# Scan stage: the routed answers are weighed at the end of ScalarE's work on a sequence, and added one sequence further ahead

## The chip, the cores and the metric

The kernel runs on one core of one Trainium2 chip. The core has five engines that each run their own instructions in order: TensorE (PE, matrix products into PSUM), VectorE (DVE), ScalarE (ACT), GpSimd (POOL) and SyncE (SP, which here only issues transfers). They meet through semaphores: an instruction waits until a counter has reached a value, and everything behind it on its engine waits too. The metric is the device time of the whole kernel in microseconds.

## The reference

The kernel computes two transformer layers on an input of 16 sequences of 512 tokens with 128 channels:

```
x = x + 0.5 * ffn0(layernorm(x));  x = x + attention(layernorm(x));  x = x + 0.5 * ffn0(layernorm(x))
x = x + 0.5 * experts(layernorm(x))
x = x + gla(layernorm(x))
x = x + 0.5 * experts(layernorm(x))
```

The change lies in the stage that computes `gla`, the gated linear attention, which scans over the 512 tokens of each sequence for 16 heads of 8 key and 8 value channels:

```
q = softmax(x @ Wq);  p = softmax(x @ Wf);  k = 1 - p;  v = x @ Wi
S = S * p + k * v;  o = q * S (summed over the key channels);  out = o @ Wo
```

The `experts` stage ahead of it gives each token the sum of two routed experts' answers, each multiplied by a gate `gk`: `h_r = (gk[..., None] * routed_topk).sum(axis=-2)`. These two products and sums are not done in the expert stage but at the start of the scan stage. The expert stage leaves the bare answers in memory, ordered by token.

## The kernel before

The program is a row of stages with a barrier between them; the scan stage (`gla_stage`) is the last but one, behind the first expert stage and ahead of the second. It works on one sequence after the other. In this text sequences are numbered 0 to 15, while the counts in the code often start at 1 (a count of s+3 is sequence s+2). Each engine has its own loop, two sequences to a body, as buffers alternate:

- SP loads the two answers of sequence s into one of two buffers (`answers[:, s % 2]`). The load of s+2 waits until s has been added.
- ACT weighs the answers (`weigh_answers`, L1981 to 1987): eight products of 128x128 by a gate. In this text that is W(s).
- POOL adds both weighed answers to x (`add_answers`, L1914 to 1919): two additions of 128x512. In this text that is A(s).
- The further steps prepare sequence s+1 while sequence s is scanned. DVE takes mean and variance of x (`layer_norm`), POOL raises the variance to the power -0.5 (`inv_std`, L1907), DVE normalises (L2117), PE turns the result (L2022), ACT copies it (L1953), PE makes the logits (L2028) and the values (L2034), DVE their maxima, ACT the exponentials (`softmax`) and the division, PE turns q and p (`turn_qp`, L2039 and L2040), and ACT copies them out (L1971, L1972). Beside that, the differences of v are split in two parts, the high one on ACT (L1980), the low one on POOL (`low_part`, L1911).
- The scan of sequence s has eight inputs (`scan_input`, L2081 and L2082, two matmuls each from the high and the low part), eight scans on DVE (L2168) and eight products by q on POOL (L1933). PE multiplies the products of the sequence before by the output weights (`output`, L2051), and DVE adds that to x (L2145).

The orders matter here. DVE in one sequence s: scans 0 and 1, mean and variance of sequence s+2, scan 2, maxima of s+1, scans 3 to 5, reciprocals and differences of s+1, output of the sequence before, normalising of s+2, scans 6 and 7. PE: scan inputs 0 to 2 of s, turning and logits of s+1, half the output of s-1, scan inputs 3 to 5, values, the other half, scan inputs 6 and 7, `turn_qp`. POOL: A(s+2), products 0 to 2, `inv_std` of s+2, products 3 to 5, `low_part` of s+1, products 6 and 7. ACT: W(s+2), then copy, softmax, values, division, high part and `turn_qp` of s+1. The waits that tie them: A(s) waits for W(s) by the counter `weighed`:

```
pool.wait_ge(weighed, s + 1)
```

and `layer_norm` of a sequence waits for its A by `x_ready`.

Of the kernel before, what the change touches and what calls it, by code (L numbers as in the profile page):

```python
# [20 lines left out]
NB, SEQ, D = 16, 512, 128  # L21
# [1777 lines left out]
def gla_stage(nc, m, name, w, ex):  # L1799
# [9 lines left out]
    DV_BANKS = 4  # L1809
    TERMS = DH + 1  # L1810
    with ExitStack() as ctx:
        def sb(n, shape, dt=F32):
            return ctx.enter_context(nc.sbuf_tensor(f"{name}_{n}", shape, dt))

        def sem(n):
            return ctx.enter_context(nc.semaphore(f"{name}_{n}"))
# [27 lines left out]
        state = [sb(f"state{k}", [P, TERMS, N]) for k in range(2)]  # L1844
# [23 lines left out]
        dv_used = sem("dv_used")  # L1868
        o_used = sem("o_used")
        term_ready = sem("term_ready")  # L1870
# [30 lines left out]
        BODIES = NB // 2  # L1901

        @block.gpsimd
        def _(pool):
            def inv_std(count):
                pool.wait_ge(var_ready, count)
                pool.tensor_tensor(rstd[:, :], var_eps[:, :], m.minus_half[:, 0:NT], ALU.pow).then_inc(rstd_ready, 1)  # L1907

            def low_part(k, count):
                pool.wait_ge(dv_high_ready, count)  # L1910
                pool.tensor_tensor(dv_low[k][:, :], dv[:, :], dv_high[k][:, :].bitcast(F32),  # L1911
                                   ALU.subtract).then_inc(dv_low_ready, 1)

            def add_answers(b, s):  # L1914
                pool.wait_ge(weighed, s + 1)
                x = x_of[:, bass.ds(s * NT + m.first, NT), :]
                pool.tensor_tensor(x, x, answers[:, b, 0, :, :], ALU.add)
                pool.drain()
                pool.tensor_tensor(x, x, answers[:, b, 1, :, :], ALU.add).then_inc(x_ready, 1)

            def sequence(i, k, more):
                for v in range(DH):
                    if v == 6:
                        low_part(1 - k, i * 2 + (k + 2))
                    if v == 0:
                        if more:
                            add_answers(k, i * 2 + (k + 2))
                        else:
                            pool.memset(idle[:, k:k + 1], 0.0).then_inc(x_ready, 1)
                    if v == 3:  # L1930
                        inv_std(i * 2 + (k + 3))
                    pool.wait_ge(dv_used, (i * 2 + k) * TERMS + (DV_BANKS + v + 1))
                    pool.tensor_tensor(state[k][:, v, :], state[k][:, v, :], qT[k][:, :],  # L1933
                                       ALU.mult).then_inc(term_ready, 1)

            add_answers(0, 0)
            inv_std(1)
            pool.memset(state[1][:, :, :], 0.0).then_inc(term_ready, 1)
            add_answers(1, 1)
            inv_std(2)  # L1940
            low_part(0, 1)
            with pool.Fori(0, BODIES - 1) as i:
                for k in range(2):
                    sequence(i, k, True)
            for k in range(2):
                sequence(BODIES - 1, k, False)

        @block.scalar
        def _(act):
            def turn(k, count):  # L1950

                act.wait_ge(xT_psum, count)
                act.activation(xTk[k][:, :], ps_T, ACT.Copy).then_inc(xT_ready, 1)  # L1953

            def softmax(k, count):

                act.wait_ge(nmax_ready, count)
                for j in range(2 * NT):
                    last = act.activation(qf[:, j, :], ps_qf[:, j, :], ACT.Exp, bias=nmax[:, j:j + 1],
                                          accum_out=qfsum[:, j:j + 1])  # L1960
                last.then_inc(qf_exp, 1)

            def divide(count):
                act.wait_ge(inv_ready, count)
                for j in range(2 * NT):
                    last = act.activation(qf[:, j, :], qf[:, j, :], ACT.Copy, scale=qfinv[:, j:j + 1])
                last.then_inc(qf_ready, 1)

            def turn_qp(k, count):
                act.wait_ge(qpT_psum, count)  # L1970
                act.activation(qT[k][:, :], ps_qT, ACT.Copy)  # L1971
                act.activation(pT[k][:, :], ps_pT, ACT.Copy).then_inc(qpT_ready, 1)  # L1972

            def values(k, count, bank):
                act.wait_ge(v_psum, count)
                act.activation(vT[k][:, :], bank, ACT.Copy).then_inc(vT_ready, 1)

            def high_part(k, count):
                act.wait_ge(diff_ready, count)
                act.activation(dv_high[k][:, :], dv[:, :], ACT.Copy).then_inc(dv_high_ready, 1)  # L1980

            def weigh_answers(b, s, uses):
                act.wait_ge(answers_in[b], uses * 32)
                for k in range(2):
                    for t in range(NT):
                        last = act.activation(answers[:, b, k, t:t + 1, :], answers[:, b, k, t:t + 1, :], ACT.Copy,
                                              scale=ex.gk[:, bass.ds(s * NT + t, 1), k])
                last.then_inc(weighed, 1)

            weigh_answers(0, 0, 1)  # L1990
            weigh_answers(1, 1, 1)
            turn(0, 1)
            act.wait_ge(weights_in, N_WEIGHTS)
            act.activation(select[:, :, :], select_raw[:, :, :], ACT.Copy).then_inc(select_ready, 1)
            values(0, 1, m.psum[:, 7, :])
            high_part(0, 1)
            softmax(0, 1)
            divide(1)
            turn_qp(0, 1)
            def sequence(i, k, more):  # L2000
                nxt = i * 2 + (k + 2)
                if more:
                    weigh_answers(k, nxt, i + 2)
                turn(1 - k, nxt)
                softmax(1 - k, nxt)
                values(1 - k, nxt, ps_dv[(k * USES + V_USE) % DV_BANKS])
                divide(nxt)
                high_part(1 - k, nxt)
                turn_qp(1 - k, nxt)

            with act.Fori(0, BODIES - 1) as i:
                for k in range(2):
                    sequence(i, k, True)
            for k in range(2):
                sequence(BODIES - 1, k, False)

        @block.tensor
        def _(pe):
# [288 lines left out]
```

## Time and profile before

| what | value |
|---|---|
| time, median of 3 runs | 2626.99 us (2618.39 to 2627.38) |
| the profiled execution's own time | 2616.45 us |
| its span | 2614.7 us |
| busy share of the span: PE, DVE, ACT, POOL | 81%, 73%, 55%, 49% |
| scan stage, from its first instruction on DVE to the next stage's first on POOL | 1651.27 to 2017.84 us of the span |

The rows below come from one execution. A row of a timeline has the start in us from the span's start, the duration in us of the instructions merged in it, the engine, the line, the operation, output and inputs, the count, and in brackets the idle time of the engine before it and who ended that. A row of the waits has who waited for whom, the sum in us, the number of times and the longest. A row of the windows has the stretch, and for each engine its busy time and count of instructions, then the clock that was granted to TensorE (1.00 is 2.4 GHz, 0.50 is 1.2 GHz).

### The profile page before, as it was taken

The numbers are of one execution on the slowest core, as the hardware profiler recorded it, in microseconds if no ns is written. First come the engines' busy times: TensorE is split into PE (matmuls) and PEld (weight loads), VectorE is DVE, ScalarE is ACT, GpSimd is POOL, SyncE is SP. The second block draws the span as 40 slices with busy tenths as digits, with TensorE's granted clock in tenths as the row PEclk, the third lists the DMA queues.
The fourth block names the chain that finished last, engine by engine and source line by source line (L and its number), as shares of the span: only waits on it lengthen the run. The fifth ranks groups of instructions, "written<-read, shape, count | busy, mean of one in ns | idle before, by whom it ended". The sixth has DMA issues, their size and how long they took to land. (4 is left out here: it accounts for less than half of the span.)

```text
span 2614.7 us, 50653 instructions
## 1 busy us (share of the span) xinstructions
PE 2112.2 (81%) x15620; PEld 1559.3 (60%) x15620; DVE 1906.7 (73%) x5089; ACT 1430.8 (55%) x2918; POOL 1284.8 (49%) x1209
## 2 busy tenths in 40 slices
PE   6668887887888876689979999298997899799990
PEld 5634444444444445567767887177776777678870
DVE  6676666666666666689867777288887898677775
ACT  4305555555555555577756666255453777566660
POOL 2242322322422424538874667377775388746661
PEclk8758999999999998889999999599999899999995
DMA  2021121121121124401135675110101011357657
GB/s 70 18 85 63 63 75 63 62 75 62 62 78 59 65 79 135 157 10 39 46 135 191 237 239 195 57 30 24 31 9 37 9 39 46 131 197 241 233 194 193
DMA packets 146722, 250.55 MB, mean 96 GB/s; under 512 B 20306, under 2 KB 100228, under 8 KB 136031
## 3 DMA queue, kind: packets, MB, share of 16 engines
q1 hardware_dynamic: 128350, 213.90, 24.7%
q0 software_dynamic: 18176, 34.14, 3.9%
q8 instruction: 111, 1.82, 0.3%
q14 instruction: 85, 0.69, 0.1%
HBM read 165.20 MB, written 85.63 MB: 96 GB/s over the span
## 5 line engine op out<-in xcount | busy, mean ns | idle before, releaser
L1043 DVE TENSOR_REDUCE attn_rowmax<-psum 128x1 f32<-128x512 f32 (+3 forms) x748 | 448.6, 635 | 237.7 <-PE psum L848 236.5
L791 ACT ACTIVATE attn_probs<-psum 128x512 f32<-128x512 f32 (+1 forms) x704 | 374.2, 562 | 389.0 <-PE psum L848 381.6
L839 PE MATMUL psum<-attn_qs,attn_ks 51*128 51x512 bf16 (+3 forms) x1024 | 256.1, 316 | 73.4 <-ACT attn_probs L791 68.1
L839 PE MATMUL psum<-attn_ks,attn_qs 48*128 48x512 bf16 (+3 forms) x1088 | 276.1, 324 | 7.5 <-DVE attn_rowmax L1043 5.6
L1361 POOL DMA_INDIRECT experts_answers<-ffn1a_y_rows,ffn1a_out_row x156 | 164.2, 1053 | 113.4 <-ACT ffn1a_y_rows L1431 73.5
L1361 POOL DMA_INDIRECT experts_answers<-ffn1b_y_rows,ffn1b_out_row x156 | 157.0, 1006 | 119.5 <-ACT ffn1b_y_rows L1431 81.7
L848 PE MATMUL psum<-attn_mask_qk 64*128 64x64 bf16 (+2 forms) x1496 | 195.4, 213 | 0.0
L839 PEld LDWEIGHTS psum<-attn_qs,attn_ks 51*128 51x128 bf16 x1024 | 82.5, 98 | 169.4 <-ACT attn_probs L791 101.2
L1729 DVE TENSOR_TENSOR ffn1a_hl<-ffn1a_h,ffn1a_hh 128x1024 fp32r<-128x1024 f32 x142 | 174.0, 1225 | 11.0 <-issue 0.4
L1729 DVE TENSOR_TENSOR ffn1b_hl<-ffn1b_h,ffn1b_hh 128x1024 fp32r<-128x1024 f32 x142 | 174.0, 1225 | 10.9 <-issue 0.4
L848 PE MATMUL psum<-attn_mask_kq 64*128 64x64 bf16 (+2 forms) x1408 | 181.2, 209 | 0.0
L1933 POOL TENSOR_TENSOR gla_state<-gla_state,gla_qT 128x512 f32<-128x512 f32 x128 | 160.8, 1277 | 41.5 <-DVE gla_state L2168 40.9
L1350 POOL DMA_INDIRECT experts_slots<-ffn1b_xs,ffn1b_rows x128 | 153.1, 1196 | 38.5 <-issue 38.5
L1350 POOL DMA_INDIRECT experts_slots<-ffn1a_xs,ffn1a_rows x128 | 152.1, 1188 | 38.3 <-issue 38.3
L955 PE MATMUL psum<-attn_probs,attn_v_aug 128*32 128x512 f32 (+3 forms) x2048 | 151.1, 436 | 13.4 <-ACT attn_probs L791 13.4
L848 PEld LDWEIGHTS psum<-attn_mask_qk 64*128 64x128 bf16 x1496 | 143.4, 101 | 25.2 <-issue 7.7
L2168 DVE TENSOR_TENSOR_SCAN gla_state<-psum,gla_pT 128x512 f32<-128x512 f32 x128 | 148.9, 1203 | 8.9 <-ACT gla_pT L1972 5.8
L693 POOL TENSOR_TENSOR attn_qparts<-attn_q_rot,attn_q_rot_sin 128x512 bf16<-128x512 f32 x18 | 22.8, 1269 | 264.4 <-DVE attn_q_rot_sin L1035 264.4
L848 PEld LDWEIGHTS psum<-attn_mask_kq 64*128 64x128 bf16 x1408 | 129.8, 99 | 35.5 <-issue 1.6
L2051 PEld LDWEIGHTS psum<-gla_w_orep,gla_state 128*128 128x128 f32 x1088 | 130.9, 194 | 13.4 <-issue 7.7
L2051 PE MATMUL psum<-gla_w_orep,gla_state 128*128 128x128 f32 x1088 | 134.1, 277 | 4.1 <-POOL gla_state L1933 4.1
L1727 DVE CAST ffn1b_hh<-ffn1b_h 128x1024 fp32r<-128x1024 f32 x142 | 100.3, 706 | 48.4 <-ACT ffn1b_h L1405 48.2
(424 smaller groups left out, 6292.4 us busy)
## 6 DMA issues: line engine op xcount, KB each, us to landing
ffn1a_w_ring<-experts_packed SPq DMA_DIRECT2D x39, 1026.5 KB, 5.1
ffn1b_w_ring<-experts_packed SPq DMA_DIRECT2D x39, 1026.5 KB, 5.1
attn_qs<-attn_spread SPq DMA_DIRECT2D x72, 192.0 KB
attn_ks<-attn_spread SPq DMA_DIRECT2D x72, 192.0 KB
ffn1a_x_in<-experts_slots SPq DMA_DIRECT2D x39, 264.0 KB, 4.9
ffn1b_x_in<-experts_slots SPq DMA_DIRECT2D x39, 264.0 KB
gla_answers<-experts_answers SPq DMA_DIRECT2D x32, 256.0 KB, 3.0
ffn1b_h<-experts_answers SPq DMA_DIRECT2D x16, 512.0 KB, 5.5
```

The source lines that it names most:

```text
L791: act.activation(probs[:, j % RING, 0:n], ps_exp[j % 2][:, 0:n], ACT.Exp, scale=SCALE).then_inc(exp_ready, 1)
L839: last = pe.matmul(out[:, a * n:(a + 1) * n], stationary[k][r * ROWS:r * ROWS + rows, at, tile_of(w)], moving[k][r * ROWS:r * ROWS + rows, ...
L848: return pe.matmul(tile, table[rows, part, 0:P], along(table[rows, part, P:P + ROWS], 1, len(heads)), start=False, stop=(part == 1))
L955: last = pe.matmul(ps_o[32 * hh:32 * hh + 32, kt * P:N], v_aug[k][:, kt, 4 * g + hh, :], probs[:, l, at:at + n], start=(kt == 0), stop=(kt ...
L1043: dve.tensor_reduce(rowmax[:, NT - 1 - w, h:h + len(heads)], score_bank(n, j)[:, 0:len(heads) * width_of(w)].rearrange("p (a c) -> p a c", ...
L1350: pool.indirect_dma_start(out=ex.slots[:, :], out_offset=bass.IndirectOffsetOnAxis(ap=rows[:, g, k, at:at + 1], axis=0), in_=xs[:, r % XS_ ...
L1361: pool.indirect_dma_start(out=ex.answers[:, :], out_offset=bass.IndirectOffsetOnAxis(ap=out_row[:, j % OUT_RING, t:t + 1], axis=0), in_=y_ ...
L1727: dve.tensor_copy(hh[:, u % 2, cs, :], h[:, u % 2, cs, :])
L1729: dve.tensor_tensor(hl[:, u % 2, cs, :], h[:, u % 2, cs, :], hh[:, u % 2, cs, :].bitcast(F32), ALU.subtract).then_inc(split_ready, 1)
L1933: pool.tensor_tensor(state[k][:, v, :], state[k][:, v, :], qT[k][:, :], ALU.mult).then_inc(term_ready, 1)
L2051: last = pe.matmul(ps_o[:, t, :], state[1 - k][:, v, t * P:(t + 1) * P], w_orep[:, v, :] if v < DH else w_o[:, :], start=(v == 0), stop=(v ...
L2168: dve.tensor_tensor_scan(state[k][:, v, :], bank, pT[k][:, :], 0.0, ALU.add, ALU.mult).then_inc(dv_used, 1)
```

## The change

The call of `weigh_answers` moves from the start of ACT's work on a sequence to its end, and takes the next sequence: at the start of sequence s it weighed s+2, at the end it weighs s+3. W(2) is put ahead of the loop. POOL's `add_answers` stays at the head of a sequence, and takes s+3 where it took s+2; A(2) is put ahead of the loop. The clearing of the second state buffer (L1938 before) moves ahead of A(0). As there is nothing left to weigh from sequence 13 on, the loops on ACT and POOL have 12 sequences and a tail of 4, where it was 14 and 2. PE, DVE and SP are as they were.

```diff
--- before.py
+++ after.py
@@ -1918,32 +1918,33 @@
                 pool.drain()
                 pool.tensor_tensor(x, x, answers[:, b, 1, :, :], ALU.add).then_inc(x_ready, 1)
 
-            def sequence(i, k, more):
+            def sequence(s, k, more):
                 for v in range(DH):
                     if v == 6:
-                        low_part(1 - k, i * 2 + (k + 2))
+                        low_part(1 - k, s + 2)
                     if v == 0:
                         if more:
-                            add_answers(k, i * 2 + (k + 2))
-                        else:
+                            add_answers(1 - k, s + 3)
+                        elif not isinstance(s, int) or s < NB - 1:
                             pool.memset(idle[:, k:k + 1], 0.0).then_inc(x_ready, 1)
                     if v == 3:
-                        inv_std(i * 2 + (k + 3))
-                    pool.wait_ge(dv_used, (i * 2 + k) * TERMS + (DV_BANKS + v + 1))
+                        inv_std(s + 3)
+                    pool.wait_ge(dv_used, s * TERMS + (DV_BANKS + v + 1))
                     pool.tensor_tensor(state[k][:, v, :], state[k][:, v, :], qT[k][:, :],
                                        ALU.mult).then_inc(term_ready, 1)
 
+            pool.memset(state[1][:, :, :], 0.0).then_inc(term_ready, 1)
             add_answers(0, 0)
             inv_std(1)
-            pool.memset(state[1][:, :, :], 0.0).then_inc(term_ready, 1)
             add_answers(1, 1)
             inv_std(2)
             low_part(0, 1)
-            with pool.Fori(0, BODIES - 1) as i:
+            add_answers(0, 2)
+            with pool.Fori(0, BODIES - 2) as i:
                 for k in range(2):
-                    sequence(i, k, True)
-            for k in range(2):
-                sequence(BODIES - 1, k, False)
+                    sequence(i * 2 + k, k, True)
+            for s in range(NB - 4, NB):
+                sequence(s, s % 2, s + 3 < NB)
 
         @block.scalar
         def _(act):
@@ -1997,22 +1998,24 @@
             softmax(0, 1)
             divide(1)
             turn_qp(0, 1)
+            weigh_answers(0, 2, 2)
+
             def sequence(i, k, more):
                 nxt = i * 2 + (k + 2)
-                if more:
-                    weigh_answers(k, nxt, i + 2)
                 turn(1 - k, nxt)
                 softmax(1 - k, nxt)
                 values(1 - k, nxt, ps_dv[(k * USES + V_USE) % DV_BANKS])
                 divide(nxt)
                 high_part(1 - k, nxt)
                 turn_qp(1 - k, nxt)
-
-            with act.Fori(0, BODIES - 1) as i:
+                if more:
+                    weigh_answers(1 - k, nxt + 1, i + (k + 2))
+
+            with act.Fori(0, BODIES - 2) as i:
                 for k in range(2):
                     sequence(i, k, True)
-            for k in range(2):
-                sequence(BODIES - 1, k, False)
+            for s in range(NB - 4, NB):
+                sequence(s // 2, s % 2, s + 3 < NB)
 
         @block.tensor
         def _(pe):
```

On POOL, from `inv_std` of sequence 1 to the first product in the loop. Before the change:

```order
L1907 TENSOR_TENSOR gla_rstd<-gla_var_eps,minus_half 128x4
L1911 TENSOR_TENSOR gla_dv_low0<-gla_dv,gla_dv_high0 128x512
L1942 UNCONDITIONAL_BRANCH
L1942 ISA
L1917 ISA x3
L1917 TENSOR_TENSOR x<-x,gla_answers 128x512
L1919 ISA x3
L1919 TENSOR_TENSOR x<-x,gla_answers 128x512
L1932 ISA
L1933 TENSOR_TENSOR gla_state0<-gla_state0,gla_qT0 128x512
```

And with the change, the same place on POOL:

```order
L1907 TENSOR_TENSOR gla_rstd<-gla_var_eps,minus_half 128x4
L1911 TENSOR_TENSOR gla_dv_low0<-gla_dv,gla_dv_high0 128x512
L1917 TENSOR_TENSOR x<-x,gla_answers 128x512
L1919 TENSOR_TENSOR x<-x,gla_answers 128x512
L1943 UNCONDITIONAL_BRANCH
L1943 ISA
L1917 ISA x3
L1917 TENSOR_TENSOR x<-x,gla_answers 128x512
L1919 ISA x3
L1919 TENSOR_TENSOR x<-x,gla_answers 128x512
L1932 ISA
L1933 TENSOR_TENSOR gla_state0<-gla_state0,gla_qT0 128x512
```

The pair L1917 and L1919 at the head of the loop is A(2) before and A(3) now; A(2) stands ahead of the loop. In both, the first product of sequence 0 (L1933) comes behind the pair.

On ACT, the last instructions ahead of the loop and the first in it. Before the change:

```order
L1966 ACTIVATE gla_qf<-gla_qf,gla_qfinv 128x128 x8
L1971 ACTIVATE gla_qT0<-psum 128x512
L1972 ACTIVATE gla_pT0<-psum 128x512
L2011 UNCONDITIONAL_BRANCH
L2011 ISA
L1986 ISA
L1986 ACTIVATE gla_answers<-gla_answers,experts_gk 128x128
```

And with the change:

```order
L1967 ACTIVATE gla_qf<-gla_qf,gla_qfinv 128x128 x8
L1972 ACTIVATE gla_qT0<-psum 128x512
L1973 ACTIVATE gla_pT0<-psum 128x512
L1987 ACTIVATE gla_answers<-gla_answers,experts_gk 128x128 x8
L2014 UNCONDITIONAL_BRANCH
L2014 ISA
L1954 ACTIVATE gla_xT1<-psum 128x512
```

W(2) stands behind the copies of q and p of sequence 0 in both. What moved is the loop's branch, from ahead of W(2) to behind it.

## Rows read from the trace of the kernel before

**Rows 1.** Windows: the stage's start, and 13 sequences of its loop.
```profile
1651.00:1691.00 40.00, 8.37 (x24) 6.00 (x25) 12.83 (x37) 14.53 (x46) 12.30 (x8) 0.54 0.28 87
...
1710.80:1964.45 253.65, 228.59 (x1457) 185.89 (x1457) 222.87 (x378) 133.90 (x482) 193.20 (x156) 1.00 0.08 23
```

**Rows 2.** Waits from 1690 to 2012 us: who waits for the added answers.
```profile
DVE gla_stats L2107 <- POOL x L1919: 30.3, 14, 3.5
...
POOL x L1917 <- ACT gla_answers L1986: 14.2, 8, 11.8
```

**Rows 3.** Timeline of ScalarE: weighings, and copies of p.
```profile
1710.80 2.44 ACT L1986 ACTIVATE gla_answers<-gla_answers,experts_gk 128x128 f32<-128x128 f32 x8
...
1808.34 0.59 ACT L1972 ACTIVATE gla_pT<-psum 128x512 f32<-128x512 f32 x1
1808.82 2.44 ACT L1986 ACTIVATE gla_answers<-gla_answers,experts_gk 128x128 f32<-128x128 f32 x8
...
1963.98 0.59 ACT L1972 ACTIVATE gla_pT<-psum 128x512 f32<-128x512 f32 x1
...
1983.04 0.59 ACT L1972 ACTIVATE gla_pT<-psum 128x512 f32<-128x512 f32 x1
```

**Rows 4.** Timeline of GpSimd, sequences 6 and 7.
```profile
1800.33 1.02 POOL L1907 TENSOR_TENSOR gla_rstd<-gla_var_eps,minus_half 128x4 f32<-128x4 f32 x1
1801.65 3.74 POOL L1933 TENSOR_TENSOR gla_state<-gla_state,gla_qT 128x512 f32<-128x512 f32 x3 [0.30 <-DVE gla_state L2168]
1807.26 1.43 POOL L1911 TENSOR_TENSOR gla_dv_low<-gla_dv,gla_dv_high 128x512 fp32r<-128x512 f32 x1 [1.87 <-ACT gla_dv_high L1980]
...
1811.66 1.26 POOL L1917 TENSOR_TENSOR x<-x,gla_answers 128x512 f32 x1 [0.33 <-ACT gla_answers L1986]
...
1814.58 2.50 POOL L1933 TENSOR_TENSOR gla_state<-gla_state,gla_qT 128x512 f32<-128x512 f32 x2
```

**Rows 5.** Timeline of VectorE, sequences 6 and 7.
```profile
1806.46 1.10 DVE L2117 TENSOR_SCALAR gla_xn<-x,gla_mv,gla_rstd 128x128 f32 x4
1807.48 2.33 DVE L2168 TENSOR_TENSOR_SCAN gla_state<-psum,gla_pT 128x512 f32<-128x512 f32 x2
...
1814.89 1.00 DVE L2107 BATCH_NORM_STATS2 gla_stats<-x 128x6 f32 x4 [2.26 <-POOL x L1919]
```

**Rows 6.** Timeline of TensorE: a scan input in sequence 7, then sequences 14 and 15.
```profile
1808.74 0.50 PE L2081 MATMUL psum<-gla_dv_high,gla_select 128*128 128x512 f32 x1
...
1967.12 0.60 PE L2022 MATMUL psum<-ident,gla_xn 128*128 128x128 f32 x4
...
1968.41 1.99 PE L2028 MATMUL psum<-gla_w_qf,gla_xT 128*128 128x256 f32 x8 [0.69 <-ACT gla_xT L1953]
...
1974.18 0.48 PE L2081 MATMUL psum<-gla_dv_high,gla_select 128*128 128x512 f32 x1
...
1975.66 1.02 PE L2034 MATMUL psum<-gla_xT,gla_w_i 128*128 128x512 f32 x2
...
1981.48 0.27 PE L2039 MATMUL psum<-ident,gla_qf 128*128 128x128 f32 x1
...
1986.57 0.60 PE L2022 MATMUL psum<-ident,gla_xn 128*128 128x128 f32 x4
```

**Rows 7.** Timeline of the stage's start: clearing, first addition, first normalising.
```profile
1667.89 3.93 POOL L1938 MEMSET gla_state<- 128x4608 f32 x1
1667.96 5.46 DVE L2117 TENSOR_SCALAR gla_xn<-x,gla_mv,gla_rstd 128x128 f32<-128x128 f32 x4 [1.16 <-POOL gla_rstd L1907]
1671.80 1.29 POOL L1917 TENSOR_TENSOR x<-x,gla_answers 128x512 f32<-128x512 f32 x1
```

**Rows 8.** Timeline of TensorE in the stage's start and in sequence 0.
```profile
1677.21 3.04 PE L2028 MATMUL psum<-gla_w_qf,gla_xT 128*128 128x256 f32 x8
...
1688.63 0.48 PE L2039 MATMUL psum<-ident,gla_qf 128*128 128x128 f32 x1 [8.37 <-ACT gla_qf L1966]
...
1690.25 0.78 PE L2081 MATMUL psum<-gla_dv_high,gla_select 128*128 128x512 f32 x1
...
1692.95 0.72 PE L2022 MATMUL psum<-ident,gla_xn 128*128 128x128 f32 x4
...
1694.57 1.99 PE L2028 MATMUL psum<-gla_w_qf,gla_xT 128*128 128x256 f32 x8 [0.90 <-ACT gla_xT L1953]
```

## The prediction

> **What bounds the stage now.** I read the windows first, then the waits of the scan stage, then the timeline of one sequence on each engine. In the loop PE is busy 228.59 of 253.65 us and DVE 222.87 [rows 1]. The only wait of DVE that comes back in every sequence is for the added answers: 30.3 us in 14 times [rows 2], 2.26 us in sequence 7 [rows 5]. POOL is late there because it comes from the last products of the sequence before and then adds for 2.92 us. It hardly waits for the weighing: 14.2 us in 8 times, of which 11.8 us is one wait at the start [rows 2].
>
> **What the change moves.** ScalarE's order in the loop stays the same. W(s+3) at the end of sequence s follows the same copy of p, and stands ahead of the same copy of x, as W(s+3) at the start of sequence s+1 did; only the loop's branch changes place. So no answer is weighed earlier. POOL's order is the other half: the additions at the head of sequence s were A(s+2) and are A(s+3). A(s+3) waits for W(s+3), and W(s+3) is the last thing ScalarE does in sequence s, behind the copies of q and p of sequence s+1. Those copies need DVE's scans 0 to 5 and the reciprocals of s+1 in the same sequence, so they come near the end of it. POOL therefore stands at the head of sequence s until nearly everybody else is through with it. Behind the waiting addition on POOL are all eight products of s, `inv_std` of s+2 (for which DVE's normalising waits, and behind that scans 6 and 7), and `low_part` of s+1 (for which PE's first scan input of s+1 waits). There is no circle, since W(s+3) needs none of these from the same sequence; but what ran side by side becomes one chain.
>
> **One sequence with the change**, from W to the next W, each step by its duration in the trace of before:
>
> - W: 2.44, and 0.40 until POOL's addition starts (W ends at 1808.82 + 2.44 = 1811.26, the addition starts at 1811.66) [rows 3, 4]
> - both additions, to the start of the product behind them: 1814.58 - 1811.66 = 2.92 [rows 4]
> - products 0 to 2, all inputs long there: 3.74; `inv_std`: 1.02; products 3 to 5: 3.74 [rows 4]
> - `low_part`: 1.43 (here beside the normalising), and 0.05 until PE starts at 1808.74 [rows 4, 6]
> - scan inputs 0 to 2: as long as 3 to 5, 1975.66 - 1974.18 = 1.48 [rows 6]
> - from PE's turning of x to `turn_qp`: 1981.48 - 1967.12 = 14.36, in sequence 14, where no answers are added and PE is the engine that the others wait for [rows 6]
> - from `turn_qp` to the next W: 1983.04 - 1981.48 = 1.56 to the copy of p, and 1808.82 - 1808.34 = 0.48 from there [rows 3, 6]
>
> The sum is 33.62 us. Now it is (1963.98 + 0.48 - 1710.80) / 13 = 253.66 / 13 = 19.51 us, from W(3) to the place of a W(16), had there been one [rows 3]. The difference, 14.11 us, is paid once for each of A(3) to A(15), 13 times: 183.4 us.
>
> **TensorE's clock** is a second cost. With the change PE has nothing to do from the end of `turn_qp` and one more scan input to the next `low_part`, some 15 us of each sequence. The trace has no such pause inside the loop. The nearest rows are those of the stage's start: there the granted clock is 0.54 on the mean, against 1.00 in the loop [rows 1], and after a pause of 8.37 us three scan inputs take 1692.95 - 1690.25 = 2.70 us, the turning 0.72; the logits behind it are already as fast as in the loop, 1.99 [rows 8]. In the loop it is 1.48, 0.60 and 1.99 [rows 6]. The clock was low before that pause too, so the pause alone need not have lowered it. The ends are no loss at all, and 1.22 + 0.12 + 1.05 = 2.39 us where the logits are slow too (3.04 in [rows 8]). I take what sequence 0 shows, 1.34 us: 17.4 us in 13 sequences. The Trainium skill, "TensorE: Matmul & The Clock Gate", section "What's actually happening", says that an idle array falls to 1.2 GHz and that work brings 2.4 GHz back; by it the loss comes, without it the sum is the 183.4 us alone. The trace agrees as far as the slow rows at the start go, at a mean clock of 0.54.
>
> **Does the normalising keep up?** It has to be ready, with scans 6 and 7 (2.33 us) behind it, for scan inputs 1 and 2. `inv_std` ends 10.52 us after W starts. If the normalising takes its 1.10 us [rows 5], all that is done at 13.95, ahead of `low_part` at 15.69, and costs nothing. But POOL runs products without a gap then, and in the one place where the normalising met such a stretch it took 5.46 us: it started 0.07 us behind the clearing and ended only after the addition that followed (1671.80 + 1.29 = 1673.09) [rows 7]. At worst it comes after `low_part`: 15.69 + 1.10 + 2.33 and one scan input of 0.90 at the low clock is 20.0 us, where the chain above turns x at 15.74 + 2.70 = 18.4. That is 1.6 us more in a sequence, 21 in all. I take nothing, since two of the four instructions got through at one seam of POOL's work there, and before scans 6 and 7 are missed there are three seams. The Trainium skill, "GPSIMD Engine Reference", section "Specifications", says that POOL's way into the on-chip memory is shared with VectorE's faster modes; by it the normalising is held up at least in part, and the trace agrees with its 5.46 us.
>
> **What is gained.** The wait for A at DVE's mean and variance goes, since A(s+2) is done a sequence earlier; that is inside the chain already. At the start, the clearing of 3.93 us is done while POOL waits for the first answers, and the first normalising meets the two additions of A(1) instead: about 2.4 us, as long as two additions that may hold it up, instead of 5.46; an estimate of 3 us (0 to 4.36, where it takes its 1.10). The tail of 4 sequences written out costs nothing that the trace shows; it runs beside waits.
>
> **The sum** against the profiled execution: 2616.45 + 183.4 + 17.4 - 3 = 2814 us. That execution is 10.5 us under the median of the runs; I go half of that up and predict 2820 us. Lowest: no loss by the clock and the whole gain at the start, 2616.45 + 183.4 - 4.4 = 2795. Highest: 2.39 us by the clock and 1.6 by the normalising in each sequence, 13 x 3.99 = 52, on 2626.99 + 183.4: 2862 us.
>
> **The rivals.**
>
> *The stall is not there, and the change does what its words say.* A would then be done a sequence early and DVE's 30.3 us of waiting fall away [rows 2]. For that W(s+3) would have to be done when POOL comes to the head of sequence s. It decides at the copy of p: in the trace W starts right behind it, and POOL's next addition comes 0.40 us after W, never a sequence later [rows 3, 4]. Its price would not even be the 30.3 us: sequence 14, without additions, takes 1986.57 - 1967.12 = 19.45 us on PE [rows 6], as much as the 19.51 of the others. That gives 2616 - 3 = 2613 us, and 2586 at best. Against it stands the program's order, which has no other way; 2 in 100.
>
> *The clock stays low.* After each pause of 15 us the whole block from turning to `turn_qp` would run at 1.2 GHz. By the scan inputs (2.70 to 1.48) and the logits (3.04 to 1.99) that makes 14.36 us into 22 to 26 us, 98 to 151 us more than the 183.4, so some 2910 to 2965 us. For it: the lower clock over the 40 us of the start [rows 1]. Against it: full speed at 1694.57, 6 us after PE began again at 1688.63 [rows 8]. 5 in 100.
>
> *Part of the stall is hidden*, because some step of the chain starts earlier than I see (products between others, say), so that less than 12 us are added in a sequence: under 2775 us. Nothing in the rows speaks for it; 5 in 100.
>
> **How the numbers follow.** My own case has 88 in 100, and its range is 2795 to 2862. From the others nothing has to be taken in; I round to 2790 to 2865. About 0.5% is what a measurement can tell from no change here: faster 0.01, the same 0.01 (both from the first rival), slower 0.98.
>
> **What the profile will show if this is right.** POOL's first addition waits for ScalarE's weighing in each of sequences 0 to 12, near 19 us each in the steady part; DVE's normalising waits for `inv_std` some 14 us; DVE's wait for A at the mean and variance is gone after sequence 0; PE pauses for about 15 us in each sequence, and matmuls behind the pause are longer than in the loop's middle. From W to W it is near 35 us. Sequences 14 and 15 take 19.4 us as before, and the stages around keep their times. It is wrong if W is found well ahead of the copy of p, if POOL's products run before the additions, or if W to W is under 31 or over 39 us.

## The result, and the profile after

| | before | after |
|---|---|---|
| time, median | 2623.83 us (6 runs, 2615.68 to 2627.38) | 2851.01 us (6 runs, 2844.37 to 2864.82) |
| ratio, 95% interval | | 1.0875 [1.0845, 1.0905] |
| the profiled execution's own time (span) | 2616.45 (2614.7) | 2850.48 (2848.7) |
| 13 sequences, from W(3) to the place of a W(16) | 253.66 | 486.62 |
| from one W to the next, mean | 19.51 | 37.43 |

The change makes the kernel 8.75% slower. 2820 us was forecast, with a range from 2790 to 2865.

First the waits of the scan stage of the changed kernel (who waited for whom, us in total, times, longest us), where [rows 2] answer:

```profile
POOL x L1917 <- ACT gla_answers L1987: 280.8, 14, 21.6
...
PEld psum L2084 <- POOL gla_dv_low L1911: 213.1, 15, 16.4
...
DVE gla_xn L2120 <- POOL gla_rstd L1907: 161.6, 13, 12.5
...
DVE gla_stats L2110 <- POOL x L1919: 2.9, 1, 2.9
```

The wait that went is the last line: 30.3 us in 14 times are now 2.9 us once. Three waits came in its place, one behind the other. GpSimd waits for the weighing, VectorE's normalising for GpSimd's `inv_std`, and TensorE for `low_part`. They overlap, so their sum is not the loss.

Next, ScalarE's timeline of the changed kernel: W(3), two weighings in the steady part, and the copy of p that ends the 13 sequences (compare [rows 3]):

```profile
1705.90 2.43 ACT L1987 ACTIVATE gla_answers<-gla_answers,experts_gk 128x128 f32<-128x128 f32 x8
...
2005.09 2.43 ACT L1987 ACTIVATE gla_answers<-gla_answers,experts_gk 128x128 f32<-128x128 f32 x8
...
2042.64 2.43 ACT L1987 ACTIVATE gla_answers<-gla_answers,experts_gk 128x128 f32<-128x128 f32 x8
...
2192.04 0.59 ACT L1973 ACTIVATE gla_pT<-psum 128x512 f32<-128x512 f32 x1
```

From W to W it is 2042.64 - 2005.09 = 37.55 us here. GpSimd in this sequence (compare [rows 4]):

```profile
2007.92 1.26 POOL L1917 TENSOR_TENSOR x<-x,gla_answers 128x512 f32 x1 [21.27 <-ACT gla_answers L1987]
2009.61 1.26 POOL L1919 TENSOR_TENSOR x<-x,gla_answers 128x512 f32 x1 [0.43 <-issue]
2010.83 3.70 POOL L1933 TENSOR_TENSOR gla_state<-gla_state,gla_qT 128x512 f32<-128x512 f32 x3
2014.49 1.02 POOL L1907 TENSOR_TENSOR gla_rstd<-gla_var_eps,minus_half 128x4 f32<-128x4 f32 x1
2015.48 3.70 POOL L1933 TENSOR_TENSOR gla_state<-gla_state,gla_qT 128x512 f32<-128x512 f32 x3
2019.14 1.26 POOL L1911 TENSOR_TENSOR gla_dv_low<-gla_dv,gla_dv_high 128x512 fp32r<-128x512 f32 x1
```

It stands 21.27 us for the weighing, and then works without a gap up to `low_part`. VectorE's normalising and the scans behind it (compare [rows 5]):

```profile
2015.76 4.72 DVE L2120 TENSOR_SCALAR gla_xn<-x,gla_mv,gla_rstd 128x128 f32 x4 [12.49 <-POOL gla_rstd L1907]
2020.41 2.33 DVE L2171 TENSOR_TENSOR_SCAN gla_state<-psum,gla_pT 128x512 f32<-128x512 f32 x2
```

And TensorE (compare [rows 6, 8]):

```profile
2020.46 0.80 PE L2084 MATMUL psum<-gla_dv_high,gla_select 128*128 128x512 f32 x1 [15.52 <-POOL gla_dv_low L1911]
...
2023.81 1.05 PE L2025 MATMUL psum<-ident,gla_xn 128*128 128x128 f32 x4
2025.55 3.78 PE L2031 MATMUL psum<-gla_w_qf,gla_xT 128*128 128x256 f32 x8 [0.69 <-ACT gla_xT L1954]
...
2033.30 0.48 PE L2084 MATMUL psum<-gla_dv_high,gla_select 128*128 128x512 f32 x1
...
2040.60 0.27 PE L2042 MATMUL psum<-ident,gla_qf 128*128 128x128 f32 x1
```

The pause is there (15.52 us), the logits behind it take 3.78 us where they took 1.99, and from scan input 3 on everything has its old length. The windows of this sequence show the same by the granted clock (it is the number behind POOL's count):

```profile
2005.00:2020.46 15.46, 0.00 (x0) 0.00 (x1) 4.70 (x5) 2.52 (x9) 12.05 (x10) 0.63 0.12 34
2020.46:2030.00 9.54, 8.85 (x24) 6.11 (x25) 8.24 (x17) 0.60 (x1) 2.51 (x2) 0.52 0.00 0
2030.00:2042.60 12.60, 12.50 (x90) 10.69 (x89) 5.88 (x10) 7.39 (x28) 0.00 (x0) 1.00 0.00 0
```

Over the first 9.5 us after the pause the clock is near its lower level of 1.2 GHz, then at 2.4 GHz. Sequences 2 to 13 are all like this. Sequence 1 is not: behind the same pause of 15.52 us its scan inputs and its turning are as slow, but its logits are at full speed:

```profile
1726.36 2.00 PE L2031 MATMUL psum<-gla_w_qf,gla_xT 128*128 128x256 f32 x8 [0.69 <-ACT gla_xT L1954]
```

### The profile page after: what moved, and what is told of

Same layout as the page of the kernel before. It is cut to its first block and busy times, and to the rows that moved or that the text cites. A ratio compares the mean times of both kernels' runs of the same rounds, so it can differ in the third digit from the quotient of the medians.

```text
span 2848.7 us, 50571 instructions
## 1 busy us (share of the span) xinstructions
PE 2156.5 (76%) x15620; PEld 1585.8 (56%) x15620; DVE 1925.1 (68%) x5089; ACT 1431.7 (50%) x2918; POOL 1278.7 (45%) x1209
## 5 line engine op out<-in xcount | busy, mean ns | idle before, releaser
L2084 PE MATMUL psum<-gla_dv_high,gla_select 128*128 128x512 f32 x128 | 70.1, 547 | 203.9 <-POOL gla_dv_low L1911 201.1
L2120 DVE TENSOR_SCALAR gla_xn<-x,gla_mv,gla_rstd 128x128 f32 (+1 forms) x72 | 71.8, 1055 | 162.8 <-POOL gla_rstd L1907 162.8
L1933 POOL TENSOR_TENSOR gla_state<-gla_state,gla_qT 128x512 f32<-128x512 f32 x128 | 158.9, 1267 | 35.9 <-DVE gla_state L2171 35.9
L2084 PEld LDWEIGHTS psum<-gla_dv_high,gla_select 128*128 128x128 f32 x128 | 28.5, 223 | 237.3 <-POOL gla_dv_low L1911 213.1
L1917 POOL TENSOR_TENSOR x<-x,gla_answers 128x512 f32 (+1 forms) x16 | 20.1, 1259 | 287.4 <-ACT gla_answers L1987 287.4
```

The costliest lines, as they stand in the source:

```text
L2084: pe.matmul(bank, select[:, j, :], dv_high[k][:, :], start=True, stop=False)
L2120: last = dve.tensor_scalar(xn[:, t, :], x_of[:, tile + (t + m.first), :], mv[:, t, 0:1], rstd[:, t:t + 1], ALU.subtract, ALU.mult)
```

## The experiments

Each run is compared with runs of the kernel before on the same chip. Two theories are tested first: that the loss comes from where GpSimd's additions stand, and that it comes from something else in the change. Then the part of the loss that the forecast missed is taken apart.

### ScalarE's half alone, and GpSimd's half alone

```diff
# e1_act_half: ScalarE's function as in the changed kernel, GpSimd's as before
-                if more:
-                    weigh_answers(k, nxt, i + 2)
...
+                if more:
+                    weigh_answers(1 - k, nxt + 1, i + (k + 2))
```

> Only ScalarE's half of the change: W(s+3) at the end of sequence s, with the loop of 12 sequences and a tail of 4, while GpSimd's code is that of before (A(s+2) at the head of sequence s, the clearing where it was). Theory (the loss comes from GpSimd's additions standing one sequence earlier in its order than the weighing they wait for): ScalarE's instructions come in the same order as before, so nothing changes: 2616 to 2628 us, W to W 19.5 us. Rival (weighing at the end of ScalarE's work, or the longer tail, is what costs): a large part of the 227 us appears here.

Measured: 2623.6 us, ratio 1.0006 [0.9991, 1.0021]. The wait of VectorE's mean and variance is where it was:

```profile
DVE gla_stats L2109 <- POOL x L1919: 30.4, 14, 3.5
```

```diff
# e2_pool_half: GpSimd's function as in the changed kernel, ScalarE's as before
-                            add_answers(k, i * 2 + (k + 2))
+                            add_answers(1 - k, s + 3)
```

> Only GpSimd's half: A(s+3) at the head of sequence s, A(2) and the clearing ahead, while ScalarE's code is that of before. Theory: the whole loss is here, 2845 to 2860 us, with W to W at 37.5 us and GpSimd's first addition waiting for the weighing near 20 us in sequences 0 to 12. Rival (it takes both halves, or ScalarE's place of weighing is the cause): near 2625 us.

Measured: 2852.5 us, ratio 1.0866 [1.0844, 1.0889], the whole loss, with 37.54 us from W to W (2010.30 to 2047.84) and the same wait:

```profile
POOL x L1917 <- ACT gla_answers L1987: 281.8, 14, 21.3
```

So moving the weighing to the end of ScalarE's work does nothing, and neither does the longer tail there. The additions one sequence further ahead on GpSimd do all of it.

### The waiting addition behind the work that others want

```diff
# e4_add_before_6, against the changed kernel
                     if v == 6:
                         low_part(1 - k, s + 2)
-                    if v == 0:
                         if more:
                             add_answers(1 - k, s + 3)
```

> The changed kernel with one thing moved: A(s+3) stands ahead of product 6 of sequence s, behind low_part, instead of ahead of product 0. Theory (the loss is the chain behind the waiting addition: products 0 to 5, inv_std and low_part): with these ahead of the wait, nearly all comes back. Left over is that products 6 and 7 come behind the weighing and the additions, at 8.3 us after W starts, where TensorE's output wants them at 4.8 us; less some slack that is up to 3.5 us a sequence: 2620 to 2670 us, W to W 19.5 to 23. Rival (adding one sequence further ahead costs by itself, through the buffers, the transfers or the memory traffic): over 2700 us.

Measured: 2664.9 us, ratio 1.0168 [1.0147, 1.019], 23.5 us from W to W in most sequences. Of the 227 us that the changed kernel loses, some 185 come back when the same addition, of the same sequence, with the same buffers and transfers, waits behind six products, `inv_std` and `low_part` instead of ahead of them. What is left is at the upper end of the expected time, and from W to W above what was expected. GpSimd and TensorE show why, here in one sequence:

```profile
1802.99 1.27 POOL L1917 TENSOR_TENSOR x<-x,gla_answers 128x512 f32 x1 [3.26 <-ACT gla_answers L1986]
...
1805.92 6.17 POOL L1932 TENSOR_TENSOR gla_state<-gla_state,gla_qT 128x512 f32<-128x512 f32 x5
...
1808.66 3.65 PE L2053 MATMUL psum<-gla_w_orep,gla_state 128*128 128x128 f32 x16 [2.19 <-POOL gla_state L1932]
```

Products 6 and 7 come behind the additions; the output waits 2.19 us for them, and then its first 16 matmuls take 3.65 us where they take 1.95 in the loop of before. A wait of up to 3.5 us had been expected, slower matmuls had not. This is the slowest sequence: behind waits of nearly the same length the same matmuls take from 2.05 to 3.65 us.

### Filling TensorE's pause

```diff
# e3_fill_pause, against the changed kernel, in the loop over sequences 0 to 11
                     scan_input(DH)
+                    for _ in range(26):
+                        pe.matmul(ps_T[:, 0:256], w_o[:, :], w_qf[:, :], start=True, stop=True)
```

> The changed kernel, with 26 matmuls of no use (128x256, f32, into the bank that the turned x has left) on TensorE behind the last scan input of each of sequences 0 to 11, to keep it busy through 12 of the 13 pauses; some 13 us of the 15.5. Theory (the prediction missed by 2.6 us a sequence mostly since TensorE runs at 1.2 GHz through the turning, the logits and the first output after each pause): the logits take 1.99 us instead of 3.78, the steps from the turning of x to scan input 3 take 7.1 instead of 9.5 us, W to W is near 34.8 us, the time near 2851 - 12 x 2.8 = 2817 us. Rival (the logits are slow for another reason, such as other engines' access to memory, or what is slow is the chain on GpSimd): 2845 to 2865 us.

Measured: 2855.99 us, ratio 1.0895 [1.0867, 1.0924]. Nothing came back. The matmuls took 11.39 us, which left 4.34 us of the pause, and behind that everything was as slow as without them:

```profile
2012.10 11.39 PE L2104 MATMUL psum<-gla_w_qf,gla_w_o 128*128 128x256 f32 x52
2027.82 0.80 PE L2084 MATMUL psum<-gla_dv_high,gla_select 128*128 128x512 f32 x1 [4.34 <-POOL gla_dv_low L1911]
...
2032.91 3.78 PE L2031 MATMUL psum<-gla_w_qf,gla_xT 128*128 128x256 f32 x8 [0.69 <-ACT gla_xT L1954]
```

So this run tells only that the lower clock also followed a pause of 4.34 us behind full speed (1.00 granted over the fill), in all 12 sequences. The next one fills it further, with 34 for 26:

> As the kernel with filled pauses, but 34 matmuls instead of 26, 14.9 us by the 11.39 us that 26 took; they had left a pause of 4.34 us ahead of the first scan input, and the matmuls behind it were as slow as without any filling. Theory (the pause lowers TensorE's clock, and 4.34 us are enough for that): with under 1 us left the logits take 1.99 us instead of 3.78, W to W falls from 37.5 to near 34.8 us in 12 sequences, 2851 - 33 = 2818 us. Rival (the slow matmuls have another cause): 2845 to 2865 us.

Measured: 2848.39 us, ratio 1.0881 [1.0848, 1.0914], 37.55 us from W to W. The theory fell. The scan input behind the pause is now at full speed, and the logits are not, in any of the 12 sequences:

```profile
2025.57 0.50 PE L2084 MATMUL psum<-gla_dv_high,gla_select 128*128 128x512 f32 x1 [0.89 <-POOL gla_dv_low L1911]
...
2026.79 0.50 PE L2084 MATMUL psum<-gla_dv_high,gla_select 128*128 128x512 f32 x1 [0.49 <-DVE gla_state L2178]
...
2027.91 0.80 PE L2084 MATMUL psum<-gla_dv_high,gla_select 128*128 128x512 f32 x1 [0.38 <-DVE gla_state L2178]
...
2030.67 3.78 PE L2031 MATMUL psum<-gla_w_qf,gla_xT 128*128 128x256 f32 x8 [0.69 <-ACT gla_xT L1954]
```

Scan inputs 1 and 2 each wait for a scan of VectorE (0.49 and 0.38 us), since scans 6 and 7 come late, and with scan input 2 the clock falls. The logits are slow without the long pause too; the short waits came under suspicion.

### Normalising early

```diff
# e6_inv_first, against the changed kernel
                     if v == 0:
+                        inv_std(s + 3)
                         if more:
                             add_answers(1 - k, s + 3)
-                    if v == 3:
-                        inv_std(s + 3)
```

> The changed kernel with inv_std of sequence s+2 at the head of GpSimd's sequence, ahead of the waiting additions, instead of behind product 2. Theory (the normalising is held up by GpSimd's products, which the prediction counted as nothing, and the chain is as it says): the normalising runs while GpSimd waits, in 1.10 us instead of 4.72; from low_part to the turning of x it takes 2.7 instead of 3.35 us, and inv_std's 1.02 us leaves the chain: 1.67 us less in each of 13 sequences, 2829 us. Rival (the normalising was not late enough to matter): only 1.02 us a sequence, 2838 us. Second rival (inv_std is not on the chain): 2851 us.

Measured: 2807.28 us, ratio 1.0731 [1.0708, 1.0755]; 33.96 us from W to W in the steady part (1981.10 to 2015.06), 3.6 us less and not 1.67. On the mean of 12 it is (2118.49 - 1707.24) / 12 = 34.27 us. The normalising and TensorE's steps behind the pause:

```profile
1995.48 0.79 PE L2083 MATMUL psum<-gla_dv_high,gla_select 128*128 128x512 f32 x1 [14.53 <-POOL gla_dv_low L1911]
...
1998.20 1.06 PE L2024 MATMUL psum<-ident,gla_xn 128*128 128x128 f32 x4
1999.94 1.99 PE L2030 MATMUL psum<-gla_w_qf,gla_xT 128*128 128x256 f32 x8 [0.69 <-ACT gla_xT L1953]
...
2013.17 1.11 DVE L2119 TENSOR_SCALAR gla_xn<-x,gla_mv,gla_rstd 128x128 f32 x4
```

The two terms that were expected are there: 1.02 us of `inv_std`, and 1998.20 - 1995.48 = 2.72 instead of 3.35 us for the scan inputs. The rest is the logits and what follows up to scan input 3, 5.77 us (1999.94 to 2005.71) instead of 7.75. The pause is nearly as long, 14.53 us for 15.52. What changed is that the scan inputs run one behind the other, as their scans are long done. The logits even begin sooner behind the pause than in the changed kernel (4.46 us after the first scan input, against 5.09), so they did not become fast by starting later. But the rule has exceptions: in sequences 1 and 11 of this kernel the scan inputs have no waits either, and the logits are slow, 3.78 and 3.72 us. The second of them:

```profile
2067.95 3.72 PE L2030 MATMUL psum<-gla_w_qf,gla_xT 128*128 128x256 f32 x8 [0.69 <-ACT gla_xT L1953]
```

> The changed kernel with inv_std at the head of GpSimd's sequence, and 32 matmuls of no use (14.0 us) on TensorE in the pause of 14.6 us of sequences 0 to 11. With inv_std first the scan inputs come without gaps, and the logits were at full speed (1.99 us) though the pause was there; what was still slow is scan inputs 0 to 2 (2.72 us for 1.48) and the turning (1.74 us to the logits for 1.29). Theory (the pause costs these two terms and no more; the slow logits of the changed kernel came from the gaps between the scan inputs): 1.7 us less in 12 sequences, 2807 - 20 = 2787 us, W to W 32.3 us. Rival (the pause costs nothing that filling gives back): 2807 us.

```diff
# e9_inv_first_filled, against e6_inv_first: 32 matmuls in the pause of sequences 0 to 11
                     scan_input(DH)
+                    for _ in range(32):
+                        pe.matmul(ps_T[:, 0:256], w_o[:, :], w_qf[:, :], start=True, stop=True)
```

Measured: 2784.8 us, ratio 1.0642 [1.0608, 1.0676]; 388.65 / 12 = 32.39 us from W to W (1703.65 to 2092.30). The granted clock over these 12 sequences, behind POOL's count, is 1.00:

```profile
1703.65:2092.30 388.65, 370.30 (x2112) 319.92 (x2110) 181.27 (x349) 125.62 (x445) 175.22 (x144) 1.00 0.05 15
```

The logits are at full speed in all 12. The pause's own price is therefore the scan inputs (2.72 us without the filling, 1.51 with it) and the turning (1.74 and 1.28), some 1.7 us a sequence, which is near what the forecast had put down for the clock (1.34 us). Last, the short waits were filled in the kernel where the pause was filled:

```diff
# e11_gaps_filled, against e5_fill_longer
                     for j in (0, 1, 2):
+                        if fill and j > 0:
+                            pe.matmul(ps_T[:, 0:256], w_o[:, :], w_qf[:, :], start=True, stop=True)
                         scan_input(j)
```

> The kernel with the pause filled by 34 matmuls of no use, and one more of them (0.44 us) ahead of scan input 1 and of scan input 2, where TensorE waited 0.49 and 0.38 us for VectorE's scans. With the pause filled alone, scan inputs 0 and 1 ran at full speed, and from scan input 2 on the clock was low (0.59 granted over 8 us). Theory (the short waits between the scan inputs bring TensorE's clock down or keep it down): with them filled the logits take 1.99 us instead of 3.78, W to W falls from 37.5 to near 35 us in 12 sequences, 2848 - 30 = 2818 us. Rival (the 0.89 us that are left of the pause, or something else, do it): logits at 3.78, 2840 to 2860 us.

Measured: 2817.34 us, ratio 1.0748 [1.0716, 1.078]; 34.71 us from W to W (1982.88 to 2017.59), and the logits are at full speed:

```profile
2034.23 0.50 PE L2084 MATMUL psum<-gla_dv_high,gla_select 128*128 128x512 f32 x1
...
2037.20 2.00 PE L2031 MATMUL psum<-gla_w_qf,gla_xT 128*128 128x256 f32 x8 [0.69 <-ACT gla_xT L1954]
```

Here the scans come as late as in the changed kernel, and the matmuls of no use do nothing but fill 0.49 and 0.38 us. Behind the filled pause the logits were slow in all 12 sequences with these waits, and are so in none of the 11 in which the waits are filled as well. So the short waits between the scan inputs have a part in it. They are not the whole of it. In sequence 12 of this run the pause ahead is filled (0.98 us are left) and the waits are not, and the logits are at full speed:

```profile
2103.66 0.50 PE L2084 MATMUL psum<-gla_dv_high,gla_select 128*128 128x512 f32 x1 [0.41 <-DVE gla_state L2180]
...
2104.78 0.50 PE L2084 MATMUL psum<-gla_dv_high,gla_select 128*128 128x512 f32 x1 [0.38 <-DVE gla_state L2180]
...
2106.63 1.99 PE L2031 MATMUL psum<-gla_w_qf,gla_xT 128*128 128x256 f32 x8 [0.69 <-ACT gla_xT L1954]
```

The loop of before has such waits too, with no pause ahead of them, and keeps its clock there (1.00 in [rows 1]). Its timeline of TensorE:

```profile
1789.94 0.50 PE L2081 MATMUL psum<-gla_dv_high,gla_select 128*128 128x512 f32 x1 [0.49 <-DVE gla_state L2168]
...
1791.06 0.50 PE L2081 MATMUL psum<-gla_dv_high,gla_select 128*128 128x512 f32 x1 [0.39 <-DVE gla_state L2168]
```

Counted over the seven kernels in which a pause, filled or not, stands ahead of the scan inputs (the changed one, GpSimd's half, and the five with filled pauses or early `inv_std`):

| scan inputs 1 and 2 | sequences | logits slow |
|---|---|---|
| wait for late scans | 54 | 51 |
| no waits, or waits filled | 37 | 2 |

The waits go with the slow logits nearly always, and the five exceptions, of both kinds, show that something else decides too. No run here isolates it.

### The start of the stage, and a true step ahead

```diff
# e7_clear_first, against the kernel before
+            pool.memset(state[1][:, :, :], 0.0).then_inc(term_ready, 1)
             add_answers(0, 0)
             inv_std(1)
-            pool.memset(state[1][:, :, :], 0.0).then_inc(term_ready, 1)
```

> The kernel before with the clearing of the second state buffer ahead of A(0), and nothing else of the change. Theory: the first normalising takes 3.01 us instead of 5.46, and as it starts no later, W(3) comes 2.4 to 3.6 us earlier; the rest is as before: 2619 to 2621 us, ratio 0.9985 to 0.999. Rival (the clearing was hidden): ratio 1.000.

Measured: 2614.78 us against 2617.52, ratio 0.999 [0.9978, 1.0001]. The interval just holds 1, so the time alone does not settle it. The trace does for this place: the first normalising takes 3.01 us instead of 5.46 [rows 7], and from W(0) to W(3) it is 1714.36 - 1666.00 = 48.36 us instead of 1710.80 - 1660.00 = 50.80, which is 2.44 us less.

```diff
# e8_weigh_early, against the changed kernel
                 turn(1 - k, nxt)
+                if more:
+                    weigh_answers(1 - k, nxt + 1, i + (k + 2))
                 softmax(1 - k, nxt)
...
                 turn_qp(1 - k, nxt)
-                if more:
-                    weigh_answers(1 - k, nxt + 1, i + (k + 2))
# and on GpSimd
-                    if v == 0:
+                    if v == 2:
                         if more:
                             add_answers(1 - k, s + 3)
```

> A true step ahead: W(s+3) stands behind the copy of x in ScalarE's sequence s, in its idle time of some 7.5 us ahead of the softmax, and A(s+3) ahead of product 2 of sequence s on GpSimd; the clearing is first. Theory: nobody waits for the weighing or the additions any more; VectorE's wait of 30.3 us at the mean and variance goes, but the sequences keep near 19.45 us, as 14 and 15 had without additions, as TensorE's order then sets the pace; with the clearing first 2605 to 2621 us, ratio 0.993 to 0.999. Rival (the wait at the mean and variance was on the path): 2590 to 2600 us. Second rival (additions among the products hold something else up): over 2625 us.

Measured: 2618.14 us, ratio 1.0009 [0.9992, 1.0025]. Here the weighing really comes earlier, and in the loop the additions wait for nobody. VectorE's wait for them is 2.9 us in place of 30.3, and the time is the same. Two things took its place. VectorE now waits for TensorE, in every sequence at scan 3 and in most at the output (17.1 and 6.6 us in total, where it was 3.1 and 1.0). And its normalising now meets `low_part` in every sequence, and takes 27.72 us over 13 sequences in place of 20.57. Its waits in the kernel with the early weighing:

```profile
DVE gla_state L2171 <- PE psum L2085: 17.1, 15, 3.2
DVE x L2148 <- PE psum L2054: 6.6, 14, 0.5
DVE gla_stats L2110 <- POOL x L1919: 2.9, 1, 2.9
```

```diff
# e10_weigh_early_input3, against e8_weigh_early, on TensorE
                     turn(nxt)
+                    scan_input(3)
                     logits(1 - k, nxt)
                     output(k, s, (0, 1))
-                    for j in (3, 4, 5):
+                    for j in (4, 5):
```

> The kernel with the weighing in ScalarE's idle time, and scan input 3 on TensorE ahead of the logits instead of behind half the output, where TensorE waited 0.69 us for the copy of x. Theory (with the wait for the additions gone, a ring sets the pace: scans 6 and 7, scan input 2, turning, logits, output, scan input 3, scans 3 to 5, normalising, scans 6 and 7): VectorE's 0.75 us of waiting for scan input 3 goes, 0.4 to 0.8 us in each of 14 sequences: W to W 18.8 us, 2605 to 2613 us, ratio 0.995 to 0.998. Rival (another wait takes its place, as that of the output's addition for TensorE): ratio 1.000.

Measured: 2607.84 us, ratio 0.9961 [0.9945, 0.9977]; (1842.70 - 1710.44) / 7 = 18.89 us from W to W. VectorE's wait for the scan input has gone:

```profile
DVE gla_state L2172 <- PE psum L2085: 1.5, 4, 0.4
```

This version is 0.4% faster than the kernel before, and about 0.5% faster than the one with the early weighing alone. It has the step ahead that the change's words speak of, and beside it takes away the wait that stood behind the one removed.

## Why the prediction came out as it did

The mechanism held: GpSimd's order brings A(s+3) ahead of all it has to do for sequence s, while W(s+3) comes at the end of ScalarE's sequence. The two halves of the change, run alone, show it, and so does the addition moved behind the work that others wait for. The sizes, step by step, from W to W in the sequence shown above:

| step | forecast | measured |
|---|---|---|
| W, and until the addition starts | 2.84 | 2.83 |
| both additions | 2.92 | 2.91 |
| products 0 to 2, `inv_std`, products 3 to 5 | 8.50 | 8.31 |
| `low_part`, until TensorE starts | 1.48 | 1.32 |
| scan inputs 0 to 2 | 2.70 | 3.35 |
| turning, until the logits start | 1.41 | 1.74 |
| logits, until scan input 3 starts | 5.77 | 7.75 |
| scan input 3 to `turn_qp` | 7.30 | 7.30 |
| `turn_qp` to the next W | 2.04 | 2.04 |
| sum | 34.96 | 37.55 |

(The forecast's 14.36 us from the turning to `turn_qp` and its 0.12 us for a slower turning are split here at the rows of [rows 6].)

**The step that failed is the one on the normalising**, which was put at nothing: "two of the four instructions got through at one seam of POOL's work there, and before scans 6 and 7 are missed there are three seams". It took 4.72 us. Three of its four instructions took 1.30 us each and the first 1.06, against 0.33 (the median in the loop of before), and they ended one by one with products 3, 4, 5 and `low_part`: one instruction to a seam (the end of one instruction of GpSimd), not two. The prediction's worst case for it was 1.6 us; directly it cost 0.65 us, as the scan inputs needed 3.35 us instead of 2.70. The trace of before could have told: the clearing was not the one place where the normalising met work of GpSimd. [rows 5] show the quick kind. In five of twelve sequences of the loop it runs beside `low_part`, and there one of the four takes 1.37 us and ends with it:

```profile
1864.76 2.14 DVE L2117 TENSOR_SCALAR gla_xn<-x,gla_mv,gla_rstd 128x128 f32 x4
```

**The larger part of the miss is in the term for TensorE's clock, and hangs together with that step.** It was taken as 1.34 us, with 2.39 as its upper end. In the sequence shown, the turning and the logits up to scan input 3 alone were 0.45 + 1.98 = 2.43 us slower than at full speed. Sequence 0, from which the term was read [rows 8], has its scan inputs one behind the other. In the changed kernel they wait for the late scans, and in 12 of 13 sequences the lower clock lasts through the logits. With the normalising early it did so in 2 of 13; in the others the logits took 1.99 us behind nearly the same pause, and W to W was 33.96 us in the steady part: the forecast's 34.96 less the 1.02 us of `inv_std`. So the two terms that were weighed apart hang together: a late normalising costs little by itself and in most sequences much by the clock. Why a few sequences go the other way stays open.

That the range was wide enough is partly luck. Its highest case had 3.99 us a sequence on top of the chain of 33.62, 2.39 by the clock and 1.6 by the normalising. Measured were 37.43 - 33.62 = 3.81 us, most of it by the clock.

On the whole kernel: 13 x (37.43 - 19.51) = 233.0 us in the loop, where 183.4 + 17.4 were forecast. At the start W(3) came 47.23 us after W(0) instead of 50.80, a gain of 3.57 where 3 was forecast; 2.44 of it came with the clearing alone. The stage's first weighing was 1.33 us earlier in this execution, and what lies behind the last of the 13 sequences took 5.94 us longer (656.18 against 650.24), most of it in the next stage, which the change does not touch and which was forecast to keep its time. That part is not explained. The sum, 233.0 - 3.57 - 1.33 + 5.94 = 234.0, is the difference of the two profiled executions.

What was said of the waits: GpSimd near 19 us (280.8 us in 14 times, up to 21.6), the normalising some 14 us (12.4 on the mean), TensorE's pause 15 us (15.52), the wait at the mean and variance gone after sequence 0 (2.9 us once), 19.4 us for a sequence at the end (2215.03 - 2195.58 = 19.45 between two turnings). The rival that the change does what its words say was rightly given little; and its price, "not even the 30.3 us", was measured by the early weighing: nothing at all (ratio 1.0009), as waits for TensorE and a longer normalising took its place. The rival of a clock that stays low for the whole block had a part of the truth: the clock stayed low behind the pause, but only for some 9.5 us.

## What to carry to other kernels

A step can be put further ahead only if what it waits for is put ahead too: look where its input is made in the other engine's order, and list all that stands behind the waiting instruction in its own queue. If it must wait, let it wait behind the work that others want. When a wait is taken away and nothing is gained, the next wait of the same engine names the order that has to be moved with it. And before a step's time is read from one sequence, look at the same step in the others: the normalising took 1.10 or 2.14 us in the loop of before, and a rule read from the quick kind misled.

## What the runs showed of the hardware that was not expected

- Four instructions of VectorE (128x128, f32, input and output in on-chip memory, 0.33 us each) needed 4.72 us while GpSimd ran operations of 128x512 without a gap: one ended with each of them.
- TensorE's clock did not follow the long pause alone. Behind 14.53 us of pause and three scan inputs without waits the logits ran at full speed in most sequences. Behind a pause of 0.89 us and scan inputs with waits of 0.49 and 0.38 us between them the clock fell (0.59 granted over 8 us), and with these two waits filled it was 1.00 over the same stretch. Over all kernels the logits were slow in 51 of 54 sequences with such waits and in 2 of 37 without.
- A wait of 2.19 us, in the kernel with the addition ahead of product 6, was followed by matmuls at nearly half speed (3.65 us for 1.95, 0.55 granted over 3.8 us) in one sequence, and by nearly full speed (2.05 us behind 2.17) in another.
